# Windowed attention layers: probabilities turned by VectorE in 32x32 blocks, mixes as four 32-row tiles over 512 columns, four turned token blocks in place of ten

### What is the reference?

```python
DIM, DEPTH, HEADS, DIM_HEAD, WINDOW, QK_SCALE = 128, 6, 16, 64, 32, 8.0

def local_attention(q, k, v):          # b, h, n, d = 2, 16, 256, 64
    ...
    bk2, bv2 = (look(bk), look(bv))    # keys of the window before and of the own: 64
    ...
    sim = jnp.einsum('bhwie,bhwje->bhwij', bq, bk2) * QK_SCALE
    sim = jnp.where(mask, -jnp.finfo(sim.dtype).max, sim)
    attn = jax.nn.softmax(sim, -1)
    out = jnp.einsum('bhwij,bhwje->bhwie', attn, bv2)
    return out.reshape(b, h, n, d)

def ffn_layer(x, g, bln, W1, b1, W2, b2):
    ...
    xn = (x - mu) / jnp.sqrt(var + 1e-05) * g + bln
    hg = xn @ W1 + b1
    a, gate = jnp.split(hg, 2, -1)
    return a * jax.nn.gelu(gate, approximate=False) @ W2 + b2
...
for i in range(DEPTH):
    x = attn_layer(shift_tokens(x), Wqkv[i], q_scale[i], k_scale[i], Wo[i]) + x
    x = ffn_layer(shift_tokens(x), ln_g[i], ln_b[i], W1[i], b1[i], W2[i], b2[i]) + x
```

### Which lines change?

VectorE turns each 32x32 block of a unit's normalised probabilities within its 128x512 tile, from SBUF to SBUF (`turn_probs`), in place of four TensorE transposes and a ScalarE copy. In the result the keys of one window lie on the 32 partitions of that query window's place in its half of the sequence. So a mix takes 32 keys on 32 rows: four row tiles (`c`, window c of a half) write four banks of 512 columns (16 heads by 32 queries), once for the window before and once for the own window, for each half of the sequence. The turned tokens are then four blocks of 128 (window before and own, for two halves) and fit one bank with one ScalarE copy. Items from the third on put these in the bank of the norms. The order of copies, turns and mixes in the queues follows; the two banks that had held turned probabilities now hold mixes. Some tiles share memory where they did not. The hunks left out do the same in the part that runs ahead of the main loop.

```diff
@@ -167,7 +167,9 @@
         self.k_pairs = sb("k_pairs", [P, QUADS, 2, 2, WINDOW + T])
         self.q_pairs = sb("q_pairs", [P, QUADS, 2, T])
-        self.xw = sb("xw", [P, 2, T // WINDOW + 2, P])
+        self.cross_q = sb("cross_q", [P, 4 * NT])
+        self.xw = self.cross_q[:, 0:8 * P].rearrange("p (s b n) -> p s b n", s=SEQS, b=4)
+        self.laid_k = self.cross_q[:, 8 * P:8 * P + 4 * T].rearrange("p (m a n) -> p m a n", m=2, a=2)
         self.banks = [ctx.enter_context(nc.psum_tensor(f"t_ps{i}", [P, 2, 512], F32)) for i in range(4)]
...
@@ -1163,7 +1165,7 @@
         den = sb("den", [P, 2, WINDOWS])
         rden = sb("rden", [P, 2, WINDOWS])
         prob = sb("prob", [P, 2, WINDOWS * KEYS])
-        prob_t = sb("prob_t", [P, QUADS, PAIRS_OF_WINDOWS, P])
+        prob_t = sb("prob_t", [P, QUADS, 2, 4, 2, WINDOW])
         y_t = tiles.y_t
         gate, hid = y_t[:, 0:3, :], y_t[:, 3:6, :]
...
@@ -1207,16 +1209,17 @@
         LAST = SEQS - 1
         last_tiles = slice(2 * LAST, 2 * LAST + 2)
-        def mix_bank(it, v, odd):
-
-            return p_turn[:, odd, :] if it == ITEMS - 1 and v % 2 else p_score[odd]
-
-        def mix_from(it, w):
-            return mix_bank(it, w // 2, w % 2).rearrange("p (w h n) -> p h w n", w=2, n=WINDOW)
+        p_mix = [*p_score, p_turn[:, 0, :], p_turn[:, 1, :]]
+
+        def mix_from(w):
+            return p_mix[w % 4].rearrange("p (a h n) -> p h a n", h=2, n=WINDOW)
         def mix_to(w):
-            odd, at = w % 2, WINDOW * (w - w % 2)
-            return y_t[:, 8 * odd:8 * odd + 8, at:at + 2 * WINDOW].rearrange("p h (w n) -> p h w n", w=2)
+            return y_t[:, :, WINDOW * w:WINDOW * (w + 1)].rearrange("p (h a) n -> p h a n", h=2)
+
+        def windows_bank(n):
+
+            return p_turn[:, 0, :] if n < SEQS else p_norm
         def xs_now(s):
             return xs[:, s, FRONT:FRONT + T]
@@ -1422,11 +1425,10 @@
                 act.wait_ge(var_logged, it + 1)
                 nc.scalar.activation(rstd, rstd, ACT.Exp, scale=-0.5).then_inc(root_inv, 1)
-            def copy_windows(n, i):
-
-                act.wait_ge(xw_sum, 3 * n + i + 1)
-                m = min(4, WINDOWS + 2 - 4 * i)
-                nc.scalar.copy(xw[:, n % 2, 4 * i:4 * i + m].rearrange("p w n -> p (w n)"), p_turn[:, i % 2, 0:m * P]).then_inc(xw_set, 1)
+            def copy_windows(n):
+
+                act.wait_ge(xw_sum, n + 1)
+                nc.scalar.copy(xw[:, n % 2].rearrange("p w n -> p (w n)"), windows_bank(n)).then_inc(xw_set, 1)
             def exponentials(it, u):
@@ -1437,19 +1439,12 @@
                     act.wait_ge(turned, k - 1)
                 nc.scalar.activation(prob[:, u % 2, :], p_score[u % 2][:, :], ACT.Exp, scale=QK_SCALE).then_inc(exped, 1)
-            def copy_turned(it, u):
-                act.wait_ge(turned, QUADS * it + u + 1)
-                if u == 0 and it:
-
-                    act.wait_ge(mixed, WINDOWS * it)
-                nc.scalar.copy(prob_t[:, u].rearrange("p w n -> p (w n)"), p_turn[:, u % 2, :]).then_inc(turned_out, 1)
-
             def copy_mix(it, w):
                 act.wait_ge(mixed, WINDOWS * it + w + 1)
                 if w == 0 and it:
                     act.wait_ge(out_set, it)
-                nc.scalar.copy(mix_to(w), mix_from(it, w)).then_inc(mixed_a, 1)
+                nc.scalar.copy(mix_to(w), mix_from(w)).then_inc(mixed_a, 1)
             def take_last_normed():
...
@@ -1548,49 +1535,39 @@
                 if feeds:
                     invert_deviation(b)
                 if attends:
-                    copy_turned(it, 0)
                     exponentials(it, 2)
-                    copy_turned(it, 1)
                     exponentials(it, 3)
                 if feeds:
                     nc.scalar.preload_act_table_set(GELU)
                     for m in range(3):
                         gelu(b, m)
-                if attends:
-                    copy_turned(it, 2)
-                    copy_turned(it, 3)
                 if feeds and attends:
                     nc.scalar.preload_act_table_set(LOG_EXP)
                 if makes:
                     round_inputs(n)
                 if attends:
                     copy_mix(it, 0)
+                    copy_mix(it, 2)
                 if makes:
+                    copy_windows(n)
                     square(n, 0)
                     square(n, 1)
-                    copy_windows(n, 0)
-                    copy_windows(n, 1)
-                if attends:
-                    copy_mix(it, 2)
-                if makes:
                     square(n, 2)
                     invert_norms(n, 0)
+                if attends:
+                    copy_mix(it, 4)
+                    copy_mix(it, 6)
+                if makes:
                     square(n, 3)
-                if attends:
-                    copy_mix(it, 4)
-                if makes:
                     square(n, 4)
-                if attends:
-                    copy_mix(it, 6)
-                if prepares(it):
-                    take_next_products(layer_of(it) + 1, 0)
-                if makes:
                     square(n, 5)
                     invert_norms(n, 1)
                     pair_queries(n, 0)
                     square(n, 6)
                     pair_queries(n, 1)
-                    copy_windows(n, 2)
+                if prepares(it):
+                    take_next_products(layer_of(it) + 1, 0)
+                if makes:
                     square(n, 7)
                     invert_norms(n, 2)
                 if prepares(it):
@@ -1662,7 +1639,15 @@
                 if w == 1 and it:
                     dve.wait_ge(out_set, it)
-                nc.vector.tensor_copy(mix_to(w), mix_from(it, w)).then_inc(mixed_v, 1)
+                nc.vector.tensor_copy(mix_to(w), mix_from(w)).then_inc(mixed_v, 1)
+
+            def turn_probs(it, u):
+
+                dve.wait_ge(probs_set, QUADS * it + u + 1)
+                if u == 0 and it:
+
+                    dve.wait_ge(mixed, WINDOWS * it)
+                nc.vector.transpose(prob_t[:, u].rearrange("p f a b n -> p (f a b n)"), prob[:, u % 2, :]).then_inc(turned, 1)
             def divide_last():
...
@@ -1778,18 +1767,23 @@
                     denominators(it, 0)
                     highest(it, 2)
                     denominators(it, 1)
+                    turn_probs(it, 0)
                 if feeds:
                     dve.wait_ge(root_inv, b + 1)
                     nc.vector.tensor_tensor(out=xn, in0=xc, in1=rstd, op=ALU.mult).then_inc(ln_set, 1)
                 if attends:
                     highest(it, 3)
                     denominators(it, 2)
+                    turn_probs(it, 1)
                     denominators(it, 3)
+                    turn_probs(it, 2)
                 if feeds:
                     for m in range(3):
                         dve.wait_ge(gated, 3 * b + m + 1)
                         nc.vector.scalar_tensor_tensor(out=hid[:, m, :], in0=p_hid[m][:, 0:T], scalar=b1[:, slot, m:m + 1],
                                                        in1=gate[:, m, :], op0=ALU.add, op1=ALU.mult).then_inc(hid_set, 1)
+                if attends:
+                    turn_probs(it, 3)
                 if prepares_ffn(it):
                     dve.wait_ge(w_in, 16 * (layer_of(n) + 1))
                     take_ffn_weights(nc, tiles, layer_of(n))
@@ -1809,23 +1803,19 @@
                     split_inputs(n)
                 if attends:
                     copy_mix(it, 1)
+                    copy_mix(it, 3)
                 if makes:
                     scale(n, 0)
                     scale(n, 1)
-                if attends:
-                    copy_mix(it, 3)
-                if makes:
                     scale(n, 2)
                     lay(n, 0)
                 if attends:
                     copy_mix(it, 5)
+                    copy_mix(it, 7)
                 if makes:
                     scale(n, 3)
                     lay(n, 1)
                     scale(n, 4)
-                if attends:
-                    copy_mix(it, 7)
-                if makes:
                     scale(n, 5)
                     lay(n, 2)
                     lay(n, 3)
...
@@ -1886,27 +1875,29 @@
                 pe.wait_ge(halves_sum, k + 1)
                 if t == 0 and QUADS * n + j:
                     pe.wait_ge(logged, QUADS * n + j)
-                if m == 0 and n:
-
-                    pe.wait_ge(b1_set, layer_of(n) + 1)
+                if m == 0 and n >= SEQS:
+
+                    pe.wait_ge(xw_set, n + 1)
                 nc.tensor.matmul(p_norm[:, t * T:(t + 1) * T], head_ones[:], sqs[:, m % 2, :], start=True, stop=True)\
                     .then_inc(summed, 1)
-            def turn_windows(n, i):
-
-
-                if i == 0:
-                    pe.wait_ge(shifted_in, n + 1)
-                if i == 2:
-                    pe.wait_ge(xw_set, 3 * n + 1)
```

(150 more changed lines are left out.)

20 lines of the change are left out of this document (3 added, 17 removed).

### What did one profiled run look like?

One profiled execution on the slowest core, in us unless ns is written; L12 is line 12 of the kernel. 1 busy time (PEld: TensorE's weight loads), 2 busy tenths in 40 slices (PEclk: granted clock), 3 DMA queues, 4 the chain that ended last, 5 costly groups with the idle time before them and its releaser, 6 DMA issues. The chain is left out here.

```text
span 607.5 us, 14676 instructions; the slowest of 8 cores (605.1 to 607.5 us)
## 1 busy us (share of the span) xinstructions
PE 575.0 (95%) x5490; PEld 456.3 (75%) x5490; DVE 446.4 (73%) x904; ACT 372.7 (61%) x735; POOL 330.7 (54%) x314
## 2 busy tenths in 40 slices
PE   9999998987899999999999999999998999999986
PEld 7666675775678887878878778787786878868775
DVE  5767755778886886868868688686886877868733
ACT  4677756655654747667476674766746668466442
POOL 2730000047693963969639696396962969728400
PEclk9999999998899999999999999999999999999999
DMA  8300000026122045220452204522045230412300
GB/s 186 134 1 1 2 2 1 1 80 188 57 80 56 11 128 182 70 72 10 129 182 70 71 9 122 189 71 71 6 117 198 54 88 1 113 29 52 89 1 17
DMA packets 33061, 44.65 MB, mean 73 GB/s; under 512 B 5344, under 2 KB 31968, under 8 KB 32224
## 3 DMA queue, kind: packets, MB, share of 16 engines
q1 hardware_dynamic: 19168, 31.13, 18.8%
q10 hardware_dynamic: 13824, 12.59, 6.3%
HBM read 18.27 MB, written 0.26 MB: 31 GB/s over the span
## 5 line engine op out<-in xcount | busy, mean ns | idle before, releaser
L290 POOL TENSOR_TENSOR t_w_attn<-t_w_attn 128x256 f32<-128x256 f32 x96 | 79.0, 827 | 128.2 <-ACT t_w_attn L279 121.8
L295 POOL TENSOR_TENSOR t_attn_in<-t_v_attn 128x512 f32<-128x512 f32 x96 | 130.4, 1368 | 21.4 <-DVE f_laid_k L1636 12.0
L1299 POOL TENSOR_TENSOR f_prob<-f_prob,f_rden 128x512 f32<-128x512 f32 x48 | 52.5, 1095 | 77.0 <-DVE f_rden L1658 77.0
L1994 PE MATMUL t_ps<-t_y_t,t_w_vo 128*128 128x256 f32 x384 | 90.4, 380 | 0.8 <-ACT t_y_t L1452 0.8
L285 DVE TENSOR_TENSOR t_v_attn<-t_ps,t_straight 128x512 f32<-128x512 f32 x96 | 65.7, 685 | 29.6 <-ACT t_w_attn L279 16.2
L1994 PEld LDWEIGHTS t_ps<-t_y_t,t_w_vo 128*128 128x128 f32 x384 | 72.7, 190 | 11.2 <-ACT t_y_t L1452 1.4
L279 ACT ACTIVATE t_w_attn<-t_ps 128x512 f32<-128x512 f32 x96 | 57.0, 595 | 36.0 <-PE t_ps L274 33.0
L272 PE MATMUL t_ps<-t_xs_hi,t_wqk_hi 128*128 128x256 f32 x192 | 64.3, 335 | 2.5 <-issue 1.9
L286 DVE TENSOR_TENSOR t_v_attn<-t_ps,t_crossed 128x512 f32<-128x512 f32 x96 | 65.2, 679 | 0.0
L1892 PE MATMUL t_ps<-t_w_attn,t_head_ones 128*128 128x256 f32 x192 | 57.7, 391 | 0.0
L578 ACT ACTIVATE a_prob<-t_ps,a_negmax 128x128 f32<-128x128 f32 (+1 forms) x128 | 47.0, 427 | 16.0 <-DVE a_negmax L751 9.1
(11 more groups left out here) (194 smaller groups left out, 1237.1 us busy)
## 6 DMA issues: line engine op xcount, KB each, us to landing
t_raw<-w_layers SPq DMA_DIRECT2D x6, 2632.0 KB, 12.3
t_k_pairs<-f_laid_k SPq DMA_DIRECT2D x192, 64.0 KB, 2.1
t_q_pairs<-f_laid_q ACTq DMA_DIRECT2D x96, 128.0 KB, 2.3
t_w_attn<-w_attn SPq DMA_DIRECT2D x1, 576.0 KB, 5.2
t_trig<-consts SPq DMA_DIRECT2D x1, 512.0 KB, 7.1
t_attn_in<-x SPq DMA_DIRECT2D x2, 128.0 KB, 3.4
out<-stream SPq DMA_DIRECT2D x1, 256.0 KB, 2.4
t_w_attn<-w_attn SPq DMA_DIRECT2D x1, 196.0 KB, 4.5
```

The lines of the kernel that those rows point to most:

```text
L290: nc.gpsimd.tensor_tensor(out=t.sqs[:, m % 2], in0=t.sq[:, m % 2, 0], in1=t.sq[:, m % 2, 1], op=ALU.add)\
L295: nc.gpsimd.tensor_tensor(out=t.rot[:, k % 3], in0=t.up[:, k % 2], in1=t.vp[:, k % 2, ::-1, :], op=ALU.add)\
L1994: last = nc.tensor.matmul(p_att, w_vo[:, layer_of(it) % 2, head, :], y_t[:, head, :], start=(head == 0), stop=(head == HEADS - 1))
```

### What were the times without the change?

| what | value |
|---|---|
| time, median of 3 | 613.65 us (613.23 to 614.87) |
| span of the profiled execution, slowest core | 607.5 us (cores from 605.1 to 607.5) |
| TensorE matmul busy | 575.0 us (95%), 5490 instructions |
| TensorE weight load busy | 456.3 us (75%) |
| VectorE busy | 446.4 us (73%), 904 instructions |
| ScalarE busy | 372.7 us (61%), 735 instructions |
| GpSimd busy | 330.7 us (54%), 314 instructions |
| mean granted TensorE clock, slowest core | 0.994 |

### What happened to the run time?

Change in run time: +5.8%.

The changed kernel took 648.98 us (median; 648.14 to 650.17) against 614.13 us for the kernel before in the same comparison: ratio 1.0577, 95% interval 1.0538 to 1.0616. It is slower by 35 us where 592 us was forecast. The profiled executions have spans of 607.5 and 647.7 us. A span is that of the slowest core; wherever the spans of all cores stand beside a time, the time is 1.8 us above the longest, so a span of 607.5 us belongs to a time near 609 us (an estimate), and the loss lies between 35 and 40 us.

A forecast was written before the change was run, and what follows sets the result against it. The prediction took TensorE to bound the projection part outright and the softmax chain to hold the other; 1.0 plus 0.9 us saved, 1.9 us over 12 items, near 22 us, gave 592 us, range 578 to 609.

The forecast's parts named there:

- TensorE bounds the second part outright: Projections, mixes and output sums: 24.80 us a period, with TensorE busy for all 24.80 and so setting its length.
- 0.9 + 0.5 less 0.5: Second part: 0.9 us from token transposes, 0.5 from mixes, less 0.5 lost to VectorE and GpSimd; 0.9 us gained.
- The mixes cost 4.5 us an item, less 0.5: Mixes on TensorE: 4.5 us an item before, 0.5 us less afterwards, as fewer groups start and drain.
- Softmax part: 1.0 of 2.5 us should show: Softmax and feed-forward: probability transposes leaving TensorE free 2.5 us an item, of which only about 1.0 shows.
- The forecast's first part: Softmax and feed-forward, put at 15.40 us a period, TensorE busy 14.07 and VectorE 10.80.
- A block turn takes 0.68 us: Each added VectorE turn of probabilities, sized like the 128x512 copy: 0.68 us, four making 2.7 us an item.
- The wait from the last probabilities to the mix shrinks: The wait through transpose and copy to the mix was to get shorter; no size given.
- A period of 40.2 us: The layers' repeating period, taken as 40.2 us: 15.40 for softmax and feed-forward, 24.80 for projections, mixes and output sums.
- The way to the other side: Row tiles not overlapping, or turns well over 1 us: period about 1 us longer, near 625 us; slower given 0.13.
- The sum, 1.9 us saved over 12 items: Whole kernel: 1.0 us from the first part and 0.9 from the second, over 12 items near 22 us.

### Why was the prediction wrong?

**The main cause.** The mixes' new form and place cost most, and not the turns as such. With the new mixes, token blocks and order, but with TensorE turning the probabilities as before from the second item on, the kernel was already 4.2% slower (636.11 us against 609.65). By the mean span of a core, from its first to its last instruction, that is 25.8 us, where the whole change costs 38.0 (606.2 to 644.2). It loses in two places. First, in the part from the first projection to the next mean, 24.37 us a period against 22.93. TensorE has 0.5 us less to do there than before (in one period of the full change 22.99 us against 23.48) but waits 1.9 us. The changed kernel's waits are 11.6 us in all for GpSimd's sums of squares and 10.9 us for VectorE's scalings, about 2 us a period, where the kernel before had none and 0.7 us. Before, four mix blocks of 1.13 us stood there, one ahead of the projections and three between them, and covered these waits; now there are two of 2.0 us, one ahead of the projections and one at a single later spot. Second, at the start: over the eight cores the first mean comes 7 us later, with and without the moved turns. There TensorE waits 1.2 us until VectorE's fourth turn has ended, runs its first mixes at half clock (3.80 us instead of 2.00), and waits 2.7 us ahead of the first output sum, which is slow as well (2.47 us instead of 1.89). Both kernels turn the first item's probabilities on VectorE, so these 7 us belong to the mixes and the turns together; the other 19 us, 3.1%, are the mixes' own.

**The rest is the clock, and it comes with the turns.** In the full change TensorE is idle for 2.13 us ahead of the ffn output (the matmuls that give the feed-forward's result), because the transposes that used to lie there are gone and the gated products come no sooner: VectorE, which makes them, now has the turns to do. Over the next 5.07 us the granted clock was 0.66, a mix of the two levels of 1.2 and 2.4 GHz. The part from that output to the projections takes 5.29 us instead of 3.50. Two or four matmuls that compute nothing, put into that wait, brought it to 4.13 us and the mean span of a core from 644.2 to 633.0 us, 1.7%. With the old transposes in place it was 3.73 us. With turns of 32 columns instead of 512 on VectorE it was 3.95 us, the part ahead of it fell from 11.46 to 10.77 us (means of eight cores), and the mean span was 621.6 us. The length of the last wait alone does not decide it: in the changed kernel blocks behind a wait of 0.70 us took up to 2.85 us, and with the short turns none behind a wait of 1.69 us took over 1.56. The Trainium skill ("TensorE: Matmul & The Clock Gate", "HAM oscillation — how this bites in real kernels") describes a kernel that starts each burst of matmuls at half rate after a wait for data. The trace agrees in kind, 0.66 behind the 2.13 us wait, though the waits there are longer ones.

**Point by point.**

- *"TensorE bounds the second part outright."* True for the kernel before: busy for 23.48 of 23.48 us. The conclusion drawn from it was the step that failed first: that less work there, 0.9 + 0.5 less 0.5, shortens it by 0.9 us. It grew by 1.4, since TensorE waits 1.9 us in it. A part whose TensorE is full because its filler is well placed can stop being TensorE-bound when the filler is lumped.
- *The mixes cost 4.5 us an item, less 0.5.* Right as work: 2 x 2.00 us at full clock. One block of six full-row instructions of 256 columns took 1.46 us, 0.243 each; from that an instruction of 512 columns is estimated at 0.49, and 16 on 32 rows took 2.00 us, 0.125 each, so by this estimate four tiles ran 3.9 times as fast as one. The Trainium skill ("TensorE: Matmul & The Clock Gate", "Measured speedup vs the span model") has 3.07 for four row tiles of 512 columns; here the overlap was better, and what was measured decides.
- *Softmax part: 1.0 of 2.5 us should show.* This is the second step that failed. The forecast's first part reaches from the mean to the projections, 15.11 us before and 16.70 after: 0.2 us was gained ahead of the feed-forward output and 1.8 lost behind it, 1.6 of them against the 3.73 us that the same new mixes take there at full clock. With 12 of an item's 16 transposes taken away and nothing added, the part ahead of the ffn output lost 1.2 us a period and the kernel 1.8%; with the four turns added and nothing taken away the kernel rose by 0.9%. So the move by itself would be worth about 0.9% by the sum of the two, 5 us. In the real change the move costs rather than pays: 644.2 against 631.7 us of mean span, 2.0% on top of the new mixes.
- *A block turn takes 0.68 us.* Measured 0.674.
- *The wait from the last probabilities to the mix shrinks.* It did, but the mix was then held by the ffn output ahead of it in TensorE's queue.
- *A period of 40.2 us.* Misread: the windows overlapped the next period; it is 38.0.
- *The way to the other side*, 625 us by row tiles that do not overlap or turns well over 1 us, had the direction and neither cause: the tiles overlapped, and the turns were fast.
- *The sum, 1.9 us saved over 12 items.* A period grew by 3.0 us, 29.9 us in ten. The clock had no term in the sum, nor had the start of the layers, 7 us.

**What stays open.** That the unfilled waits are the 1.4 us was shown by their amount, not by a kernel that is free of them. Moving the first mix block behind two projections brought the mean span to 648.3 us, ratio 1.070, since TensorE then waited 14.1 us in all for the tokens that this block had covered. Cutting the blocks in halves at the old places removed the waits for GpSimd and VectorE but added 24.1 us ahead of the output sums, which now need all eight copies, and gave 1.086. So a rival stays: that the ring of projection, squares on ScalarE and GpSimd, and scaling and laying on VectorE sets this part once the mixes have changed place. How the 7 us at the start divide between mixes and turns was not tried apart.

### What carries over to other kernels?

Instructions on a full engine are of two kinds: work that bounds it, and work that happens to cover another engine's latency. Before taking any out or merging blocks, ask for each what wait it covers; a 2 us block fits no 1 us hole. Add up what the clock does in the wait that opens: two idle microseconds slowed the next five here, and matmuls that compute nothing were worth 1.7% of the time. When outputs are regrouped over banks, check how many copies the first consumer now needs.

### What was not expected of the hardware?

VectorE's product of two SBUF tiles ahead of the feed-forward takes longer in the changed kernel. Groups of VectorE before, then after:

```profile
L1783 DVE TENSOR_TENSOR t_y_t<-t_y_t 128x256 f32<-128x256 f32 x12 | 5.1, 425 | 2.5 <-ACT t_y_t L1423 2.2
```

```profile
L1773 DVE TENSOR_TENSOR t_y_t<-t_y_t 128x256 f32<-128x256 f32 x12 | 10.2, 852 | 2.2 <-ACT t_y_t L1426 2.2
```

In both kernels it runs beside GpSimd's normalising. What differs is which of the two starts first. Timelines before, then after:

```profile
306.51 0.42 DVE L1783 TENSOR_TENSOR t_y_t<-t_y_t 128x256 f32<-128x256 f32 x1
306.57 1.27 POOL L1299 TENSOR_TENSOR f_prob<-f_prob,f_rden 128x512 f32<-128x512 f32 x1 [1.06 <-DVE f_rden L1658]
```

```profile
322.48 0.67 DVE L1650 STREAM_TRANSPOSE f_prob_t<-f_prob 128x512 f32<-128x512 f32 x1
322.65 1.04 POOL L1302 TENSOR_TENSOR f_prob<-f_prob,f_rden 128x512 f32<-128x512 f32 x1 [1.01 <-DVE f_rden L1635]
323.08 0.89 DVE L1773 TENSOR_TENSOR t_y_t<-t_y_t 128x256 f32<-128x256 f32 x1
```

Before, VectorE is ahead by 0.06 us and keeps its 0.42 us, and GpSimd's takes 1.27 us instead of 1.04. After, the block turn stands ahead of the product, GpSimd is ahead by 0.43 us and keeps its 1.04 us, and VectorE's takes 0.89 us. The runs bear this out: with the turns added to the kernel before the product has a median of 902 ns, and with turns of 32 columns, or with TensorE turning as before, 426 ns. The block turn, with one SBUF source, takes 674 ns beside the same GpSimd work. The Trainium skill ("SBUF — State Buffer", "SBUF: two separate sides") says that a VectorE operation with two SBUF inputs and a GpSimd operation that reads SBUF take a shared port by an exclusive lock, and that the one that starts first has it for its whole instruction; these rows agree with that. TensorE waits for this product 6.2 us in all in the changed kernel and 0.2 us before. No run moved it without the turns, so its share of the loss is not known.
